# A two-expert layer sorted by pairs of experts instead of once per choice

### Which function is being tuned?

```python
logits = xt @ Wr + br
probs = jax.nn.softmax(logits, axis=-1)
top_p, top_idx = jax.lax.top_k(probs, TOP_K)          # TOP_K = 2 of E = 8
weights = top_p / top_p.sum(axis=-1, keepdims=True)
...
xn = (xt - mu) * jax.lax.rsqrt(var + LN_EPS)          # xt: 16384 x 128
xe = xn[None, :, :] * ln_g[:, None, :] + ln_b[:, None, :]
h = jax.nn.gelu(jnp.einsum('end,edh->enh', xe, W1) + b1[:, None, :], approximate=False)   # H = 512
y = jnp.einsum('enh,ehd->end', h, W2) + b2[:, None, :]
...
out = (weights[:, :, None] * sel).sum(axis=1)         # sel: the y of the token's two experts
```

### What was edited?

Tokens are sorted once, by the unordered pair of their two experts (28 pairs). A slab is 128 rows of one pair and goes through both experts; the two weighted results and the residual are summed in SBUF and stored once, without accumulation. There are 156 slabs: 16384 tokens and up to 127 padding rows for each pair, rounded up to a multiple of 12. Gain, offset and first bias of each expert are folded into its W1 by TensorE and VectorE during the last streams (a constant 1 is added to the normalized row, which carries the bias through the product), so the rows are only centred and scaled. The first product is one float32 product with 128 columns instead of three float32r products with 256. The table of slabs is built from 28 counts with smaller operations and laid along the free axis by two matmuls. Unused rows at the end of each pair's region are filled by 29 DMAs of 128 rows (before: 18 of 256).

The diff, cut to its core:

```diff
+    COUPLES = [(low, high) for low in range(NE) for high in range(low + 1, NE)]
+    PAIRS = len(COUPLES)
+    SLAB = P
...
-    SLABS = (TOKENS + NE * (SLAB - 1)) // SLAB
-    SLABS += -SLABS % 4
+    EACH = 12
+    SLABS = (TOKENS + PAIRS * (SLAB - 1)) // SLAB
+    SLABS += -SLABS % EACH
     FAR = 1 << 20
...
+            def fill(c):
+                if c < PAIRS:
+                    at = sp.value_load(pad_row[0:1, c:c + 1], min_val=c * REGION, max_val=c * REGION + TOKENS)
+                    dst = sorted_rows[bass.ds(at, SLAB), :]
+                else:
+                    dst = sorted_rows[PAIRS * REGION:PAIRS * REGION + SLAB, :]
+                sp.dma_start(dst, pad[:, :].bitcast(F32)).then_inc(pads_in, 16)
...
+                if n >= EACH:
+                    m = n - EACH
+                    sp.wait_ge(y_stored[m % 4], 16 * (m // 4 + 1))
+                at = sp.value_load(slab_row[0:1, n:n + 1], min_val=0, max_val=PAIRS * REGION)
+                sp.dma_start(rows_in[n % EACH], sorted_rows[bass.ds(at, SLAB), :]).then_inc(slab_in[n % EACH], 16)
...
+            def load_weights(u):
+                e = sp.value_load(slab_exp[0:1, u // 2, u % 2:u % 2 + 1], min_val=0, max_val=NE - 1)
+                if u >= 8:
+                    sp.wait_ge(hidden_psum, u - 7)
+                sp.dma_start(w1_in_use[u % 8], w1_all[:, bass.ds(e, 1), :].rearrange("p o h -> p (o h)")
+                             ).then_inc(w1_in[u % 8], 16)
...
+            for c in range(PAIRS + 1):
+                fill(c)
+            sp.wait_ge(w1_folded, NE)
+            for u in range(8):
+                load_weights(u)
+            sp.wait_ge(pads_in, 16 * (PAIRS + 1))
+            sp.wait_ge(scattered, 16 * STREAMS * TILES)
+            for n in range(4 + AHEAD):
                 load_rows(n)
...
+                load_weights(2 * n)
+                load_weights(2 * n + 1)
+                if n + AHEAD < SLABS:
...
+            def scatter(s, tiles):
+                for t in tiles:
+                    nc.gpsimd.indirect_dma_start(
+                        out=sorted_rows, in_=state[s][:, t, :], in_offset=None,
+                        out_offset=bass.IndirectOffsetOnAxis(ap=slot[:, s, t:t + 1].bitcast(U32), axis=0),
+                    ).then_inc(scattered, 16)
...
+            def scale(n):
+                if n >= 4:
+                    pool.wait_ge(rows_normed, n - 3)
+                pool.wait_ge(slab_in[n % EACH], 16 * (n // EACH + 1))
+                nc.gpsimd.tensor_tensor(row_scale[n % 4][:, :], rows_in[n % EACH][:, VAR:VAR + 1], minus_half[:, 0:1],
+                                        ALU.pow).then_inc(scale_pow, 1)
...
-            second = [(s, t) for s in range(STREAMS) for t in range(TILES)]
-            done = 0
-            for j in range(SLABS):
-                upto = min(len(second), len(second) * (j + 1) // (SLABS - 8))
-                for s, t in second[done:upto]:
-                    scatter(s, t, 1)
-                done = upto
-                store(j)
-            for j in range(SLABS):
-                store(SLABS + j)
+                nc.gpsimd.indirect_dma_start(
+                    out=out_rows, in_=y_out[n % 4], in_offset=None,
+                    out_offset=bass.IndirectOffsetOnAxis(ap=rows_in[n % EACH][:, TOKEN:TOKEN + 1].bitcast(U32), axis=0),
+                    bounds_check=TOKENS - 1, oob_is_err=False).then_inc(y_stored[n % 4], 16)
+            for n in range(4):
+                scale(n)
+            for n in range(SLABS):
+                if n + 4 < SLABS:
+                    scale(n + 4)
+                store(n)
...
+                nc.vector.tensor_tensor(hot[s % 4][:, :, :], over_t(pair_code[:, :]), over_e(tp[:, 2, :], PAIRS),
+                                        ALU.is_equal).then_inc(hot_ready, 1)
...
+                linked(nc.vector.tensor_tensor(pl, pl, hot[s % 4][:, :, :], ALU.mult))
+                linked(nc.vector.tensor_reduce(rank[:, :], pl, AX.X, ALU.add))
...
+                    route(a)
+                if k == FOLD_FROM - 1:
+                    dve.wait_ge(x3_ready, 14)
+                    nc.vector.tensor_scalar(fold_wide, fold[:, :].unsqueeze(2).to_broadcast([P, NE, D]), 1.0 / D, None,
+                                            ALU.mult).then_inc(fold_ready, 1)
+                if 0 <= k - FOLD_FROM - 1 < NE // 2:
+                    for e in range(2 * (k - FOLD_FROM - 1), 2 * (k - FOLD_FROM)):
+                        dve.wait_ge(fold_psum, e + 1)
+                        nc.vector.scalar_tensor_tensor(w1_all[:, e, :], w1_all[:, e, :], params[:, e, 0:1], psW[e % 2],
+                                                       ALU.mult, ALU.add).then_inc(w1_folded, 1)
...
-            def split_rows(j, o):
-                dve.wait_ge(slab_32, j + (o + 1))
-                nc.vector.tensor_copy(rows_T[o % 4][:, 0, :], turned_32[o % 2]).then_inc(slab_hi, 1)
-                dve.wait_ge(slab_hi, j + (o + 1))
-                nc.vector.tensor_tensor(rows_T[o % 4][:, 1, :], turned_32[o % 2], rows_T[o % 4][:, 0, :].bitcast(F32),
-                                        ALU.subtract).then_inc(slab_turned, 1)
...
+            def normalize(i, o):
+                rows = rows_in[o % EACH]
+                if o >= 2 or not_first(i):
+                    dve.wait_ge(slab_flip, i * EACH + (o - 1))
+                dve.wait_ge(scale_pow, i * EACH + (o + 1))
+                nc.vector.tensor_scalar(normed[o % 2], rows[:, 0:D], rows[:, MEAN:MEAN + 1], row_scale[o % 4][:, :],
+                                        ALU.subtract, ALU.mult).then_inc(rows_normed, 1)
+            def finish(i, o, again=True):
+                rows, out_at = rows_in[o % EACH], y_out[o % 4]
+                for x in range(2):
+                    e = expert_of(i, o, x)
+                    dve.wait_ge(y_psum, i * (2 * EACH) + (2 * o + x + 1))
+                    nc.vector.tensor_tensor(y_sum[x], psY[x], b2_all[:, bass.ds(e, 1), :].rearrange("p o d -> p (o d)"),
+                                            ALU.add).then_inc(y_biased, 1)
+                    if x == 0 and again:
+                        dve.wait_ge(y_stored[o % 4], i * (4 * EACH) + 16 * (o // 4))
+                    dve.wait_ge(y_biased, i * (2 * EACH) + (2 * o + x + 1))
+                    last = nc.vector.scalar_tensor_tensor(out_at, y_sum[x], rows[:, WEIGHT + x:WEIGHT + x + 1],
+                                                          rows[:, 0:D] if x == 0 else out_at, ALU.mult, ALU.add)
                 last.then_inc(y_ready, 1)
...
+            def gelu(i, o):
+                act.wait_ge(hidden_psum, i * (2 * EACH) + (o + 1))
...
+                nc.scalar.activation(hidden[o % 4], psH[o % 4], ACT.Gelu).then_inc(hidden_ready, 1)
+            def turn(i, o):
+                act.wait_ge(slab_flip, i * EACH + (o + 1))
+                nc.scalar.activation(turned_T[o % 4], psX[o % 2], ACT.Copy, bias=1.0).then_inc(slab_turned, 1)
...
-                        last = nc.tensor.matmul(psH[c], w1[:, w, c * P:(c + 1) * P], x[:, r, :],
...
+            def turn(i, o):
+                pe.wait_ge(rows_normed, i * EACH + (o + 1))
...
+            def first_product(i, o):
...
                 for c in range(HC):
...
+                    last = nc.tensor.matmul(psH[o % 4][:, c, :], w1[:, c * P:(c + 1) * P], turned_T[o // 2 % 4],
+                                            start=True, stop=True)
+                last.then_inc(hidden_psum, 1)
...
+                for c in range(HC):
+                    last = nc.tensor.matmul(psY[o % 2], hidden[o % 4][:, c, :],
+                                            w2_all[:, bass.ds(e, 1), c, :].rearrange("p o d -> p (o d)"),
+                                            start=c == 0, stop=c == HC - 1, skip_group_check=True)
...
+                for o in range(2 * EACH):
+                    first_product(i, o)
+                    if o % 2 == 0 and (not end or o < 2 * EACH - 4):
+                        turn(i, o // 2 + 2)
+                    if not first or o >= 2:
+                        second_product(i, o - 2, expert_of(i, o - 2))
```

More of the change, by code:

```diff
@@ L130, in network @@
         descend = sb("descend", [P, NE])
[L131 removed]
+        pair_code = sb("pair_code", [P, PAIRS])
+        region_0 = sb("region_0", [P, PAIRS])
+        pair_steps = sb("pair_steps", [P, 4, PAIRS])
+        slab_j = sb("slab_j", [P, 2])
+        frac = sb("frac", [P, P])
         ids = sb("ids", [P, B], I32)
[L133 to L135 removed]
+        logits = [sb(f"logits{j}", [P, TILES, NE]) for j in range(2)]
@@ L157, in network @@
-        pad = sb("pad", [P, SUBS, ROW], I32)
-        PARAMS = 2 + HC
-        params = sb("params", [P, NE, PARAMS])
+        tops = [sb(f"tops{j}", [P, 8, TILES]) for j in range(4)]
+        parts = [sb(f"parts{j}", [P, 2, TILES]) for j in range(4)]
+        norms = [sb(f"norms{j}", [P, 2, TILES]) for j in range(2)]
+        hot = [sb(f"hot{j}", [P, TILES, PAIRS], BF16) for j in range(4)]
```

(246 more changed lines are left out.)

430 lines of the change are left out of this document (111 added, 319 removed).

### What did one profiled run look like?

The page is one execution under the profiler, slowest core; times in us unless marked ns, Lnnn a source line. Parts: engine busy times, 40 slices in busy tenths (PEclk is TensorE's granted clock), DMA queues, the critical chain, the costliest instruction groups (busy, mean ns, idle before and its releaser), DMA issues.

```text
span 2791.2 us, 60236 instructions
## 1 busy us (share of the span) xinstructions
PE 2396.8 (86%) x18831; PEld 2316.6 (83%) x19088; DVE 2160.5 (77%) x6138; ACT 1912.3 (69%) x2436; POOL 2301.1 (82%) x1704
## 2 busy tenths in 40 slices
PE   6729999999999999999999999975067677789996
PEld 5729999999999999999999999965066666679996
DVE  5889999999999999999999998656233333346553
ACT  3679999999999999999999993221033333346553
POOL 4669999999999999999999999677545555557887
PEclk9969999999999999999999999986577787789998
DMA  9000000000000000000000000221244443448885
GB/s 269 34 0 1 0 0 0 0 0 0 0 0 0 0 0 0 0 0 0 0 0 0 0 0 16 81 74 41 74 159 134 136 132 128 136 154 220 207 210 116
DMA packets 159791, 162.16 MB, mean 58 GB/s; under 512 B 17948, under 2 KB 113741, under 8 KB 159712
## 3 DMA queue, kind: packets, MB, share of 16 engines
q1 hardware_dynamic: 126176, 126.98, 14.6%
q0 software_dynamic: 33536, 34.27, 6.0%
HBM read 45.34 MB, written 42.43 MB: 31 GB/s over the span
## 4 chain that ended last, share of the span: by engine, by line
DVE 55%; PE 18%; issue 15%; POOL 5%; another core or an unknown queue 2%; ACT 2%; SPq 1%; ACTq 1%; DMA 1%; DVEq 0%; POOLq 0%
DVE pair_stats L639 24%; DVE state L682 18%; PE psum L1264 6%; DVE state L661 6%; PE psum L1254 5%; POOL out_dram L569 4%; PE psum L1104 3%; DVE it_vars L643 2%; PE psum L1094 1%; DVE x_stats L639 1%; ACT state L972 1%; PE psum L1213 1%; POOL x_rstd L481 1%; PE psum L1242 1%
## 5 line engine op out<-in xcount | busy, mean ns | idle before, releaser
L1104 PEld LDWEIGHTS psum<-w_ffn,turned 128*128 128x128 f32 x7680 | 1009.2, 192 | 36.0
L1104 PE MATMUL psum<-w_ffn,turned 128*128 128x128 f32 x7680 | 1012.7, 275 | 12.8 <-issue 0.2
L508 POOL TENSOR_TENSOR it_rstd<-it_vars,minus_half 128x8 f32<-128x8 f32 x480 | 786.2, 1638 | 0.0
L511 POOL TENSOR_TENSOR state<-state,it_rstd 128x768 f32<-128x768 f32 x480 | 708.9, 1477 | 37.6
L639 DVE BATCH_NORM_STATS2 pair_stats<-state 128x6 f32<-128x256 f32 x1920 | 684.6, 416 | 0.0
L1094 PE MATMUL psum<-ident,state 128*128 128x128 f32 x4352 | 602.5, 282 | 78.1 <-DVE state L678 42.7
L1094 PEld LDWEIGHTS psum<-ident,state 128*128 128x128 f32 x4352 | 481.6, 144 | 97.7 <-issue 75.7
L682 DVE SCALAR_TENSOR_TENSOR state<-state,psum 128x1024 f32<-128x1024 f32 x464 | 560.3, 1208 | 0.0
L957 ACT COPY turned<-psum 128x1024 f32<-128x1024 f32 x480 | 485.9, 1012 | 74.0 <-PE psum L1094 36.1
L967 ACT ACTIVATE state<-state 128x1024 f32<-128x1024 f32 x480 | 512.6, 1068 | 30.5 <-DVE state L678 9.1
L964 ACT ACTIVATE state<-psum 128x1024 f32<-128x1024 f32 x464 | 480.9, 1036 | 0.0
(11 more groups left out here) (183 smaller groups left out, 1949.2 us busy)
## 6 DMA issues: line engine op xcount, KB each, us to landing
w_parts<-w_split SPq DMA_DIRECT2D x144, 512.0 KB
resid<-sorted_rows SPq DMA_DIRECT2D x144, 133.0 KB
resid<-in_x_dram SPq DMA_DIRECT2D x16, 512.0 KB, 7.2
state<-in_adj_dram SPq DMA_DIRECT2D x16, 512.0 KB, 7.3
out_dram<-adjT,tokens_out POOLq DMA_INDIRECT x288
sorted_rows<-state,slot POOLq DMA_INDIRECT x256
adjT_dram<-adjT SPq DMA_DIRECT2D x7, 512.0 KB, 2.6
adjT<-adjT_dram SPq DMA_DIRECT2D x7, 512.0 KB, 3.6
```

The costliest lines, as they stand in the source:

```text
L508: nc.gpsimd.tensor_tensor(it_rstd[s % 8][:, :], it_vars[s % 4][:, :], minus_half[:, 0:TILES], ALU.pow).then_inc(it_pow, 1)
L511: nc.gpsimd.tensor_tensor(values[s][:, 0:POOL_TILES, :], values[s][:, 0:POOL_TILES, :], wide(it_rstd[s % 8][:, 0:POOL_TILES]), ALU.mult).t ...
L1104: last = nc.tensor.matmul(dst[:, t, :], stationary(t), moving(t), start=bias is None and m == 0, stop=m == len(terms) - 1, skip_group_chec ...
```

### What were the times without the change?

| | |
|---|---|
| time, median of 3 runs | 2786.15 us (2783.0 to 2798.52) |
| the profiled execution | 2792.99 us, its span 2791.2 us |
| busy share of the span: PE, DVE, ACT, POOL | 86%, 77%, 69%, 82% |
| mean granted TensorE clock (1 is full) | 0.92 |

### What happened to the run time?

The kernel now needs 1.5% more time.

The kernel became slower: 2830.04 us (median of 10 runs, 2821.49 to 2837.9) against 2786.62 us of the kernel before in the same series. The ratio is 1.0154, with a 95% interval of 1.013 to 1.0179. The profiled execution took 2822.64 us, its span is 2820.8 us (before: 2791.2 us).

A forecast was written before the change was run, and what follows sets the result against it. TensorE was expected to become the expert stage's limit, 156 slabs at 4.05 us making 630 us. A start near 2015 us, 630 and a tail of 10 make 2655, less 5: 2650 us, between 2590 and 2735.

The forecast's parts named there:

- The time of the products: Expert stage: sixteen float32 products take 3.58 us per slab, 3.8 with one transpose; 156 slabs are 590 us.
- The handover: Expert stage: 0.25 us added per slab for the transpose waiting on VectorE, making 4.05 us, 630 us in all.
- What was taken for the limit before: Expert stage before: GpSimd's four indirect DMAs per slab (6.6 us), then accumulating stores at 3.7 to 3.8 us per slab.
- Ahead of the experts: Before the first expert product: perhaps 30 us given back, about 10 lost to fills; start near 2015 instead of 2035 us.
- The way to a slower end: Expert stage: short handovers hold TensorE's clock near 0.80, 5.1 us a slab, end about 2820 us; slower had chance 0.04.

### Why was the prediction wrong?

Forecast were 2650 us, between 2590 and 2735; measured were 2830 us, and slower than before instead of faster.

The main cause of the measured outcome is a stop of TensorE in every slab of the expert stage, where it waits for rows that VectorE normalizes and, behind that wait, for a register load: 5.23 us per slab, of which the products and the transpose fill 3.68. When the transpose was emitted half a slab later, so that the normalized rows were there in time, the stop was gone, the slab took 3.68 us and the kernel 2603.81 us, 226 us less. With the stop, a slab costs as much as one did before (755 us for 144 slabs, 5.25 each) and there are 156 of them, because room is kept for up to 127 padding rows in each of 28 pairs. Twelve slabs of 5.23 us are 63 us; against them stand 30 us by which the stage starts earlier and 3 us by which 144 slabs are shorter at 5.23 instead of 5.25. The span grew by 29.6 us.

Point by point:

- **The time of the products: right.** Sixteen float32 products and a transpose were put at 3.8 us per slab and TensorE was expected to become the limit. Without the stop it is, at 3.68 us, in a stretch where its weight loads fill 199.31 of 200 us.
- **The handover: this is the step that failed.** The prediction added "0.25 us per slab, because the transpose two slabs ahead waits for VectorE to finish an older slab and normalize, longer than the one first product TensorE has in between". The wait was the right one and its visible idle time is 0.26 us, but the term was 1.55 us: all that the stop costs besides that idle time was put at nothing. The load of the expert's index into a register stands behind that wait in TensorE's program; with the load moved ahead of the wait alone, the kernel took 2706.41 us and a slab 4.40 us, so 0.83 us of the stop were the load. The other 0.72 us are the wait itself and the start behind it; in that run the weight loads stood idle for 0.45 us ahead of the transpose and for 0.17 us behind it. That the rest is the draining and refilling of TensorE's pipe is our reading; no run separates it. At 156 slabs the missing 1.3 us are 203 us, the products give back 19 us, as they took 3.68 instead of 3.8 us, and the two together explain why the stage took 815 instead of 630 us.
- **What was taken for the limit before.** GpSimd was seen as the limit of the first half of the expert stage, with four indirect DMAs per slab, and its accumulating stores as that of the second. The change took that load away (58 and 77 us busy in 100 before, 31 after), and it is indeed no limit any more; with the stop mended the stage took 587 us (2011.6 to 2598.8) instead of the 755 of the kernel before. TensorE's own work did not shrink: 156 slabs of 3.68 us are 574 us, where 144 of 3.44 us, the pace of the kernel before when nothing else held it, would be 495. That GpSimd alone held the first half of the kernel before at 6.6 us per slab was not tested and stays an inference.
- **Ahead of the experts: nearly right.** The first expert product was expected at 2015 us and started at 2006. The 30 us forecast from smaller power operations, shorter tables and one pipeline slot less came: 25 us ahead of the last row number, 6 us between it and the end of the tables; the three were not tested one by one. The 10 us added for 29 padding fills instead of 18 did not come, since they took 30.74 us against 31.80: a fill of 128 rows cost 1.06 us, one of 256 rows 1.77 us.
- **The way to a slower end: right in kind, wrong in mechanism.** A slab of 5.1 us and an end at 2820 us were given as the strongest way to a slower end, by way of a clock held near 0.80; slower had a chance of 0.04 in all. That its end lies so near the measured one is luck, as the clock had no part in the loss. The slab took 5.23 us, but at a granted clock of 1.00, the 2.4 GHz level, in every 100 us from 2100 to 2700, with the matmuls busy for 81 us in 100. In the kernel before a stretch with 73 us had been granted 0.80. So the stop cost its own length here and nothing through the clock. The prediction weighed the clock and not the idle time itself.

### What carries over to other kernels?

When slabs become smaller and the work moves to TensorE, follow the order of its instructions once around the loop and ask for each wait which other engine's chain it closes and how much queued work lies in between: here a chain of bias, weighting and normalization (0.29 + 0.35 + 0.34 us and the handovers) stood against one first product of 0.9 us, and moving one line by half a slab was worth 226 us. A register load behind such a wait added 0.83 us to it here, though no row of the profile carries it; put it ahead of the wait, or have no wait. And read a TensorE stop from the weight loads, as the matmuls' idle time showed about 1.0 of 1.55 us and the weight loads' 1.4.

### What did the runs show of the hardware that was not expected?

- A register load on TensorE that stands behind a transpose waiting on VectorE cost 0.83 us per slab; the same load cost nothing measurable with products queued ahead of it (2603.81 us with the load behind the transpose and 2599.73 us with it ahead, intervals overlapping).
- The granted clock stayed at 1.00 with a stop of about 1.5 us in every 5.23 us of the stage.
- The end of the gap was put down to ScalarE's gelu (28.4 us in 200 us, 38 times) although moving a register load alone made that wait vanish: a releaser in the profile is the last signal seen, not the proven cause.
